# A decoder layer in fp32: the first product of the cross-attention's MLP over both token tiles at once

**Profile.** One profiled execution on the slowest core, in us unless ns is written; L12 is line 12 of the kernel. 1 busy time (PEld: TensorE's weight loads), 2 busy tenths in 40 slices (PEclk: granted clock), 3 DMA queues, 4 the chain that ended last, 5 costly groups with the idle time before them and its releaser, 6 DMA issues.

```text
span 299.8 us, 9750 instructions
## 1 busy us (share of the span) xinstructions
PE 283.1 (94%) x3458; PEld 228.7 (76%) x3470; DVE 224.0 (75%) x423; ACT 237.7 (79%) x641; POOL 173.0 (58%) x368
## 2 busy tenths in 40 slices
PE   7897999999999999999999999999999999999664
PEld 6465777787888887779798888788878877788443
DVE  1149758585765655999948888898687979999994
ACT  0669988977289578999998769997888798698682
POOL 8234058154746691387745584526538878767861
PEclk9999999999999999999999999999999999999999
DMA  7999100000000000000000000000000000010012
GB/s 212 343 366 357 57 1 3 2 0 2 3 3 3 2 2 2 1 2 2 1 21 20 3 2 20 2 4 2 17 3 3 8 12 2 2 38 20 20 52 70
DMA packets 12103, 12.67 MB, mean 42 GB/s; under 512 B 1685, under 2 KB 11289, under 8 KB 12057
## 3 DMA queue, kind: packets, MB, share of 16 engines
q1 hardware_dynamic: 10648, 11.40, 11.6%
q10 hardware_dynamic: 1408, 0.67, 0.8%
HBM read 9.96 MB, written 2.10 MB: 40 GB/s over the span
## 4 chain that ended last, share of the span: by engine, by line
PE 71%; POOL 9%; DVE 7%; issue 6%; DMA 3%; ACT 2%; SPq 1%; DVEq 0%; POOLq 0%; ACTq 0%
PE bank L1947 8%; PE bank L2141 8%; PE bank L2150 7%; PE bank L2029 7%; PE quad L2114 5%; PE bank L2132 5%; PE quad L2008 4%; PE bank L1953 4%; PE quad L2091 3%; PE bank L2041 3%; PE bank L2170 3%; DMA xres<-in_x 3%; PE bank L2189 2%; PE bank L1941 2%; PE bank L1980 2%
## 5 line engine op out<-in xcount | busy, mean ns | idle before, releaser
L964 ACT ACTIVATE c_p<-quad 77x512 f32<-77x512 f32 x64 | 33.8, 596 | 7.3 <-PE quad L2118 7.3
L927 ACT ACTIVATE a_p<-bank 128x512 f32<-128x512 f32 x48 | 27.2, 608 | 7.7 <-PE bank L2029 7.4
L918 ACT ACTIVATE a_sB<-quad,a_nmB 128x256 f32<-128x256 f32 x64 | 29.8, 491 | 4.2 <-DVE a_nmB L1454 4.1
L2141 PE MATMUL bank<-c_y,xw_s 128*128 128x128 f32 x256 | 32.0, 278 | 0.4 <-DVE c_y L1520 0.4
L2141 PEld LDWEIGHTS bank<-c_y,xw_s 128*128 128x128 f32 x256 | 30.1, 192 | 1.4 <-issue 1.0
L2150 PE MATMUL bank<-xw_s,c_h 128*128 128x256 f32 x128 | 30.8, 383 | 0.0
L1501 DVE TENSOR_REDUCE c_nm<-quad 128x16 f32<-128x1232 f32 x16 | 23.0, 1436 | 7.6 <-PE quad L2091 7.3
L2150 PEld LDWEIGHTS bank<-xw_s,c_h 128*128 128x128 f32 x128 | 23.2, 190 | 3.1 <-ACT c_h L973 0.2
L1604 DVE SCALAR_TENSOR_TENSOR f_h<-bank,f_s,fb_s 128x512 f32<-128x512 f32 x28 | 20.4, 743 | 6.9 <-PE bank L2170 4.1
L918 ACT ACTIVATE a_sA<-a_mA,a_nmA 128x128 f32<-128x128 f32 x64 | 25.2, 411 | 0.0
L973 ACT ACTIVATE c_h<-bank,xb_s 128x128 f32<-128x128 f32 x64 | 18.3, 374 | 7.1 <-PE bank L2141 7.1
(11 more groups left out here) (167 smaller groups left out, 778.1 us busy)
## 6 DMA issues: line engine op xcount, KB each, us to landing
out<-f_o SPq DMA_DIRECT2D x16, 128.0 KB, 1.7
xres<-in_x SPq DMA_DIRECT2D x1, 1536.0 KB, 10.0
c_p<-in_wqT SPq DMA_DIRECT2D x2, 512.0 KB, 7.0
c_p<-in_wo SPq DMA_DIRECT2D x1, 1024.0 KB, 9.7
f_h<-in_fw1T SPq DMA_DIRECT2D x1, 1024.0 KB, 12.2
fw_t<-in_fw2T SPq DMA_DIRECT2D x1, 1024.0 KB, 11.2
xw_s<-in_xw SPq DMA_DIRECT2D x2, 512.0 KB, 9.4
fb_s<-in_fb SPq DMA_DIRECT2D x1, 512.0 KB, 6.4
```

Of the source, the lines that this page charges most:

```text
L918: nc.scalar.activation(s[:, r, c, :], scores, ACT.Exp, bias=nm[:, r, c:c + 1], accum_out=a_sum[:, qt, c, r:r + 1]).then_inc(sa.sem["act"], 1)
L927: nc.scalar.activation(dst, src, ACT.Copy).then_inc(sa.sem["act"], 1)
L964: nc.scalar.activation(c_p[0:M, :, qt * P:(qt + 1) * P].rearrange("p (c j g) t -> p c j g t", c=KC, g=Q2)[:, :, j, :, :], quad[0:M, j, :]. ...
L2141: last = mm(bank("xm", f"w1{t}", i)[:, m * P:(m + 1) * P], xw1_s[:, c, m * P:(m + 1) * P], c_y[:, t, c, :], start=c == 0, stop=c == KC - 1)
```

**Timings so far.**

- time, median of 3 runs: 301.73 us (301.10, 301.73, 301.98)
- span of the profiled execution: 299.8 us
- TensorE matmuls busy: 283.1 us (94%), 3458 instructions
- ScalarE busy: 237.7 us (79%), 641 instructions
- VectorE busy: 224.0 us (75%)
- GpSimd busy: 173.0 us (58%)
- share of TensorE in the chain that ended last: 71%
- granted TensorE clock: full in all slices

**Reference program.**

```python
x = x + attn(layernorm(x))               # 8 query heads, 2 kv heads, causal, low-rank k and v
x = x + xattn(layernorm(x), ctx)         # 16 heads over 77 context tokens
x = x + ffn(layernorm(x))                # quantised ("bitlinear") 256 -> 1024 -> 256, gelu

def xattn(x, y):
    ...
    out = softmax(q k^T * scale) v       # [8, 256, 256]
    h = relu(out @ W1 + b1)              # W1 256 x 512
    return h @ W2 + b2                   # W2 512 x 256
```

**Modification.**

`xm_w1(i, n)` is now called for one half n of the hidden features over both token tiles. Its moving operand is `c_y` of both tiles, 256 columns; two output chunks of 128 features by 256 tokens fill the bank. It waits for both tiles of `c_y`. Each ReLU goes over 128x256, two to a bank. `xm_w2(i, t)` waits for all four ReLUs, and the write of `c_y` waits for both halves of the previous batch's first product.

```diff
-            def xm_relu(i, t):
-                act.wait_ge(*xm.after("pe", f"w1{t}", i))
-                act.wait_ge(*xm.after("pe", f"w2{t}", i - 1))
-                for m in range(MC):
-                    nc.scalar.activation(c_h[:, m, t * P:(t + 1) * P], bank("xm", f"w1{t}", i)[:, m * P:(m + 1) * P], ACT.Relu,
+            def xm_relu(i, n):
+
+                act.wait_ge(*xm.after("pe", f"w1{n}", i))
+                for t in range(TT):
+                    act.wait_ge(*xm.after("pe", f"w2{t}", i - 1))
+                for k in range(2):
+                    m = 2 * n + k
+                    nc.scalar.activation(c_h[:, m, :], bank("xm", f"w1{n}", i)[:, k * T:(k + 1) * T], ACT.Relu,
                                          bias=xb1_s[:, m:m + 1]).then_inc(xm.sem["act"], 1)
...
-                dve.wait_ge(*xm.after("pe", f"w1{qt}", i - 1))
+                for n in range(2):
+                    dve.wait_ge(*xm.after("pe", f"w1{n}", i - 1))
...
-            def xm_w1(i, t):
-                free("xm", f"w1{t}", i)
-                pe.wait_ge(*xo.after("dve", f"y{t}", i))
-                for m in range(MC):
+            def xm_w1(i, n):
+
+                free("xm", f"w1{n}", i)
+                for t in range(TT):
+                    pe.wait_ge(*xo.after("dve", f"y{t}", i))
+                for k in range(2):
+                    m = 2 * n + k
                     for c in range(KC):
-                        last = mm(bank("xm", f"w1{t}", i)[:, m * P:(m + 1) * P], xw1_s[:, c, m * P:(m + 1) * P], c_y[:, t, c, :], start=c == 0, stop=c == KC - 1)
+                        last = mm(bank("xm", f"w1{n}", i)[:, k * T:(k + 1) * T], xw1_s[:, c, m * P:(m + 1) * P], c_y[:, :, c, :], start=c == 0, stop=c == KC - 1)
                 last.then_inc(xm.sem["pe"], 1)
...
             def xm_w2(i, t):
                 free("xm", f"w2{t}", i)
-                for m in range(MC):
-                    pe.wait_ge(*xm.after("act", f"relu{t}{m}", i))
+                for n in range(2):
+                    pe.wait_ge(*xm.after("act", f"relu{n}1", i))
```

The steps of all engines stand in a new order as well, with the same steps in it. The start and the end of TensorE's order:

```diff
-        pro.v2.0 pro.k2.0 pro.k0.0 pro.wq0.0 sp.xT.0 pro.wqk0.0 pro.wq1.0 pro.k3.0 pro.wqk1.0 sp.k.0 sp.q.0 sp.v.0
-        sp.xT.1 sa.suA.0 pro.wvo.0 pro.k1.0 sa.suB.0 sp.k.1 sp.q.1 sp.v.1 sp.xT.2 sa.trA1.0 sa.trB3.0 sa.trB0.0
+        pro.k0.0 pro.k2.0 sp.xT.0 pro.wq0.0 pro.wq1.0 pro.wqk0.0 pro.wqk1.0 sp.k.0 sp.q.0 pro.k3.0 sa.suA.0 sp.xT.1
+        pro.wvo.0 sp.k.1 sa.suB.0 pro.v2.0 sa.trA1.0 sp.q.1 sp.xT.2 sa.trB2.0 pro.k1.0 sp.q.2 sa.suA.1 sa.trB0.0
...
-        f1.qT1.5 f1.l1_1.5 f2.hT1.3 xs.kq1.7 xo.pv0.7 f1.l1_2.5 f2.l20.3 f1.l1_3.5 f2.hT0.4 xo.pv1.7 xm.w10.7
-        f1.qT0.6 f2.l21.3 f2.hT1.4 xm.w20.7 f1.l1_0.6 xm.w11.7 f1.l1_1.6 f1.qT1.6 f2.l20.4 xm.w21.7 f1.l1_2.6
-        f1.l1_3.6 f2.hT0.5 f2.l21.4 f1.qT0.7 f2.hT1.5 f1.l1_0.7 f1.l1_1.7 f2.l20.5 f1.qT1.7 f2.hT0.6 f1.l1_3.7
-        f1.l1_2.7 f2.l21.5 f2.hT1.6 f2.l20.6 f2.hT0.7 f2.l21.6 f2.hT1.7 f2.l20.7 f2.l21.7
+        f1.l1_3.5 xs.kq1.7 f1.l1_0.5 xo.pv0.7 f1.qT0.6 f2.hT0.4 xo.pv1.7 f1.l1_2.5 f2.l20.4 f2.l21.4 xm.w10.7 xm.w11.7
+        f1.qT1.6 f1.l1_1.6 f1.l1_0.6 xm.w20.7 f1.l1_2.6 f1.l1_3.6 f2.hT1.5 f2.hT0.5 xm.w21.7 f2.l20.5 f1.qT0.7
+        f2.hT0.6 f1.l1_0.7 f1.l1_1.7 f2.l21.5 f1.qT1.7 f1.l1_3.7 f1.l1_2.7 f2.l20.6 f2.hT1.6 f2.l21.6 f2.hT0.7
+        f2.hT1.7 f2.l20.7 f2.l21.7
```

More of the change, by code:

```diff
@@ L186 @@
+        f2.ms0.7 f2.hr0.7 f2.he0.7 f2.ms1.7 f2.hr1.7 f2.he1.7 f2.hsc1.6 f2.hsc1.7 f2.hsc0.7
     """,
@@ L1120, in _ @@
-            sa_copy(2, "A", 0)
-            xs_mT(0, 1)
-            sa_copy(2, "B", 3)
-            xs_exp(0, 0, 3)
-            xs_exp(0, 0, 0)
+            sa_copy(2, "A", 1)
+            sa_copy(2, "A", 0)
+            sp_xT(4)
+            sa_copy(2, "B", 1)
+            xs_mT(0, 0)
+            sa_copy(2, "B", 2)
+            sa_copy(2, "B", 3)
+            xs_mT(0, 1)
+            sa_copy(2, "B", 0)
             xs_exp(0, 0, 2)
             xs_exp(0, 0, 1)
-            sp_xT(4)
+            xs_exp(0, 0, 0)
@@ L1170, in _ @@
-            so_rd(3)
+            xs_exp(1, 1, 0)
+            sa_exp(3, "A", 3)
+            sp_q(5)
+            sa_exp(3, "A", 2)
+            sa_copy(3, "B", 3)
+            sa_copy(3, "A", 1)
+            sp_v(3)
+            sa_copy(3, "B", 1)
+            f1_qT(0, 0)
+            xs_mT(2, 0)
+            f1_qT(0, 1)
+            sp_k(5)
             sa_copy(3, "A", 0)
-            sp_q(5)
-            xs_exp(2, 0, 2)
             xs_mT(2, 1)
+            sp_xT(6)
             xs_exp(2, 0, 3)
@@ L1225, in _ @@
-            xs_mT(3, 0)
             f1_gelu(1, 0)
             xp_xT(4)
-            xm_relu(2, 1)
+            f1_pre(3)
+            xs_mT(3, 0)
+            f1_gelu(1, 1)
+            sa_copy(5, "B", 1)
+            f2_pre(5)
             xs_exp(3, 0, 2)
+            xs_exp(3, 0, 3)
+            xp_q(4)
             xs_exp(3, 0, 0)
-            xp_q(4)
             xs_exp(3, 0, 1)
-            xs_exp(3, 0, 3)
+            sa_copy(5, "A", 0)
             sa_copy(5, "A", 1)
+            sa_copy(5, "B", 2)
@@ L1252, in _ @@
+            xs_mT(3, 1)
+            sp_v(5)
+            f2_ssq(1, 0)
+            xs_mT(4, 0)
+            so_rd(5)
+            sa_copy(5, "B", 0)
+            xs_exp(3, 1, 0)
+            xs_exp(3, 1, 3)
+            xs_exp(3, 1, 1)
+            xs_exp(3, 1, 2)
+            f2_ssq(1, 1)
+            sp_v(6)
+            sp_xT(7)
             xs_exp(4, 0, 2)
-            sp_v(6)
+            xs_mT(4, 1)
             xs_exp(4, 0, 0)
             xs_exp(4, 0, 3)
-            f2_ssq(1, 1)
-            xs_mT(4, 1)
+            xs_exp(4, 0, 1)
@@ L1308, in _ @@
             xs_exp(5, 1, 2)
+            sa_exp(7, "A", 3)
+            sa_exp(7, "A", 0)
+            sa_exp(7, "A", 2)
             xm_relu(4, 1)
-            f1_qT(3, 0)
-            f1_qT(3, 1)
-            sa_exp(7, "A", 3)
-            f2_hT(2, 1)
-            xp_xT(6)
-            sa_exp(7, "B", 1)
-            sa_exp(7, "B", 2)
+            xp_xT(6)
+            sa_exp(7, "A", 1)
+            f1_qT(3, 1)
+            sa_exp(7, "B", 0)
+            sa_exp(7, "B", 2)
+            sa_exp(7, "B", 3)
@@ L1317, in _ @@
+            xp_q(6)
+            sa_copy(7, "A", 1)
+            sa_exp(7, "B", 1)
+            f1_pre(5)
+            xm_relu(5, 0)
+            sp_v(7)
+            sa_copy(7, "A", 0)
+            f1_gelu(3, 1)
+            f2_hT(2, 1)
+            f1_qT(3, 0)
             f2_hT(2, 0)
-            sa_exp(7, "B", 3)
-            sa_exp(7, "A", 1)
-            xp_q(6)
+            xm_relu(5, 1)
+            f2_ssq(3, 1)
             sa_copy(7, "B", 1)
-            sa_exp(7, "B", 0)
+            sa_copy(7, "B", 0)
@@ L1676, in _ @@
-            xp_ln(0)
-            pro_v(4)
-            sa_mask(2, "A")
-            sa_inv(1, "A")
-            sp_ln(4)
-            sa_inv(1, "B")
-            sa_max(2, "B")
-            sa_max(2, "A")
+            xp_ln(0)
+            sa_inv(1, "B")
+            sa_mask(2, "A")
+            sa_max(2, "A")
+            sa_max(2, "B")
+            pro_v(3)
             so_y(1, 0)
+            so_y(1, 1)
+            sa_inv(2, "B")
+            sp_ln(5)
+            so_resid(1)
             pro_mean()
-            so_y(1, 1)
@@ L1705, in _ @@
-            xs_max(1, 1)
-            xo_T(0, 1)
-            sa_max(3, "B")
-            xo_y(0, 1)
-            xm_resid(0, 0)
+            xo_T(0, 0)
+            xs_max(1, 0)
+            so_y(2, 0)
+            xo_T(0, 1)
+            so_y(2, 1)
+            xs_max(1, 1)
+            xo_y(0, 0)
+            xo_y(0, 1)
+            so_resid(2)
+            sa_max(3, "B")
+            sa_max(3, "A")
+            xp_ln(2)
             pro_v(1)
             sp_ln(6)
-            so_resid(2)
-            xp_ln(2)
+            sa_inv(3, "B")
@@ L1740, in _ @@
             so_y(3, 0)
+            f1_h(0, 2)
+            xm_resid(1, 1)
+            sa_inv(4, "A")
+            so_resid(3)
             sa_inv(4, "B")
+            xp_ln(3)
+            sa_mask(5, "A")
+            xo_y(2, 0)
+            xm_resid(1, 0)
+            f1_ln(1, 0)
+            sa_max(5, "A")
+            f1_ln(1, 1)
             xo_T(2, 1)
-            f1_ln(1, 1)
-            sa_mask(5, "A")
-            so_resid(3)
             f1_q(1, 0)
-            xp_ln(3)
-            sa_inv(4, "A")
-            f1_q(1, 1)
-            sa_max(5, "A")
+            xo_y(2, 1)
             sa_max(5, "B")
@@ L1768, in _ @@
[L1768 to L1776 removed]
+            f1_h(1, 2)
+            xm_resid(2, 1)
+            xs_max(3, 1)
+            f2_hmax(1, 0)
+            sa_inv(5, "B")
+            sa_inv(5, "A")
+            f1_ln(2, 1)
+            xm_resid(2, 0)
+            xs_max(4, 0)
+            f2_hmax(1, 1)
@@ L1824, in _ @@
-            xp_ln(6)
-            xo_y(5, 0)
-            f2_hq(2, 1)
-            f2_out(1, 0)
-            sa_max(7, "B")
-            xo_T(5, 1)
-            xm_resid(4, 1)
-            f1_h(3, 2)
-            f1_ln(4, 1)
```

(236 more changed lines are left out.)

1193 lines of the change are left out of this document (524 added, 669 removed).

**Forecast.** The prediction took TensorE to bound the kernel where the change acts. From 301.7 us it took off 2.4 us for TensorE's stream and added 0.4 us for the end, giving about 299.8 us, range 296.8 to 302.6 us.

**Outcome.** The kernel now needs 0.7% more time.

The changed kernel is slower: 303.40 us median of 4 runs (303.32 to 304.23), against 301.52 us for the kernel before (4 runs, 301.10 to 301.98). The ratio is 1.007, with a 95% interval of 1.0051 to 1.0088. The span of the profiled execution went from 299.8 to 301.5 us.

The account below looks back on a forecast made before the run.

Parts of the forecast that it names:

- TensorE bounds the kernel in the middle, and the wide form saves 2.4 us of its stream: First product, 16 calls: TensorE busy 49.95 of 50 us between 120 and 170 us; halving its instructions gains 2.4 us.
- the range of 0.8 to 4.0 us: First product over 16 calls: sixteen short instructions take 1.78 to 1.98 us, eight wide ones 1.73; the saving lies between.
- ScalarE's wider ReLUs count for nothing: ReLUs on ScalarE: half of 64 go, each remaining twice as wide; ScalarE has slack, so nothing counted beyond easier ordering.
- The reordering of the start I take as neutral.: Start of the kernel: its new order was counted as neither gain nor loss.
- Other batches fill this in the middle.: Middle: a batch's first tile comes about one call, 1.9 us, later, but work of other batches covers it.
- At the end 0.4 us are lost.: End: other batches cannot fill, but the last chain follows the second tile, which waited anyway; 0.4 us lost.
- The strongest way to the other side: Second half: tied tiles stall queues, the 2.4 us are not fully had; 303 us; slower by over 0.3% given 0.16.

**Why the prediction was wrong.**

Predicted were 299.8 us, 2.4 us gained in TensorE's stream and 0.4 us lost at the end (which adds up to 299.7); measured were 303.40 us, against 301.52 before.

The main cause is the new order of the queues. With the first product and its ReLUs put back to one tile at a time, and the new order kept on every engine, the kernel took 305.45 us against 301.46 for the kernel before: the order alone costs 4.0 us (ratio 1.0129, 1.0109 to 1.0149). The wide form brings it from 305.45 to 303.40, a gain of about 2 us. The gain was real and was half of what the order cost.

Step by step:

- *TensorE bounds the kernel in the middle, and the wide form saves 2.4 us of its stream.* The direction was right and the size too large. In one and the same order the 16 calls take 29.33 us from start to next start in the old form and 28.46 us in the wide one: 0.87 us, just inside the range of 0.8 to 4.0 us. The upper part of that range came from the slower calls of 128 columns, which were not slow for their form: the calls of 256 columns spread from 1.73 to 1.92 us as well. That the whole kernel still became about 2 us shorter (2.05 by the medians, 1.8 by the ratios to the kernel before) is partly luck for the prediction: the rest came by ways that it did not count. The Trainium skill, "TensorE: Matmul & The Clock Gate", Part 1, section "Wait — 56ns, not 53.3ns?", gives a fixed cost of about 2.5 ns for each matmul beside its columns, for back-to-back matmuls at the full clock. Over 128 instructions fewer that would be an estimated 0.3 us; these traces have 0.87 us, so by the measurement more than half of the gain in this mixed stream is something else.
- *ScalarE's wider ReLUs count for nothing.* Doubtful. Their busy time fell by 4.9 us, and behind the last `c_y` TensorE waited 0.64 us for the old ReLUs and 0.21 us for the wide ones in the same order. No run separates them from the wide products.
- *"The reordering of the start I take as neutral."* This is the step that failed. It put the order at nothing without a reason and costed the start only, while the order differs to the end: of TensorE's 338 steps 306 stand at another position in the list (a step that was only shifted by its neighbours is counted). The order costs 4.0 us. In the traces 1.3 us of it lie up to the last write of `c_y` and 2.6 us behind it; the first figure holds the variation of the start, up to 0.8 us between executions with the same steps.
- *"Other batches fill this in the middle."* Wrong in an order not made for it. In the kernel before, with four of the eight batches tied and the rest left in its order, the kernel took 311.59 us against 301.38. The lag grew by 0.9 us at batch 1, and by 8.2 us at batch 6, where TensorE waited 2.24 us for `c_y` of the second tile and 2.19 us for the ReLUs, and ran the pair at half clock, 6.72 instead of 3.69 us. A part of this is not the tie's: the ReLUs stood behind a step of ScalarE that itself waited for TensorE. In the changed kernel, with its own order, the longest waits of TensorE in the middle are only 0.8 and 0.4 us, and yet it reaches the last `c_y` only 0.24 us ahead of the kernel before.
- *At the end 0.4 us are lost.* Mis-sized: behind the last `c_y` the changed kernel needs 1.93 us more. The argument was that tile 1 had to wait for its own product anyway. But in this order that product does not hold the end: with the last batch per tile again and the rest of the new order kept up to it, the two second products started 3.22 and 1.03 us earlier, VectorE wrote the residual of tile 1 at 280.19 us all the same, and the kernel still took 303.32 us. Behind the last `c_y` VectorE had 0.5 us more to do than in the kernel before (26.35 against 25.84 us) and stood idle 1.4 us longer.
- *The strongest way to the other side, 303 us from tied tiles stalling the queues in the second half,* came close in time and was given too small a chance. Its mechanism is half right: most of the loss lies in the tail, but the order alone, with the tiles not tied, loses more than the tied kernel.

A rival that the trace suggested is excluded as the main cause. After the change the granted clock was 0.50, 1.2 of 2.4 GHz, for two stretches of 3.4 us in the last 18 us. With idle products added that kept it at 0.999 the kernel took 302.99 us, 0.4 us less, with runs that overlap. So the half clock explains about a quarter of the 1.9 us.

What stays open: which moves in the new order cost the 4.0 us. The order contains the drawing together of the two first products, so what the tie asks of the order and what else changed in it are not told apart. The feed-forward part of batch 5 is later in the new order (its gelu starts 2.45 us later), but batch 6 has made that good. Whether some order of tied tiles keeps the 2 us was not found either. Of three other orders of the changed kernel's tail none was clearly faster (303.32, 305.34 and 310.16 us), and tying the last batch alone in the kernel before cost 3.9 us.

**What to carry to other kernels.**

In a kernel whose engines run fixed, interleaved queues, the order is a part of the change and has to be costed like one: here it took back twice what the better instruction form gave. Measure form and order apart, by running the new order with the old form, before either is kept or dropped. That run also corrects the size of the gain: calls compared across two orders differed by 2.03 us, in the same order by 0.87 us. When a wider operand ties two tiles together, the price is the wait for the second tile where the queue has no other work ahead of it, and every step that the queues must move for it; both were small early and large in the last batches.

**What the runs showed of the hardware.**

- A half clock where waits and not TensorE set the pace was nearly free: 6.8 us at 0.50 near the end cost about 0.4 us. Within a pair of TensorE's own calls it cost in full: the tied first products took 6.72 us at 0.50 and 3.69 us at 1.00.
- The clock fell after some short idles. In the changed kernel it fell behind idles of 1.55 and 0.57 us that stood close together, and again behind one of 3.14 us; in the kernel with four tied batches it fell within an idle of 2.24 us. The Trainium skill, "TensorE: Matmul & The Clock Gate", Part 1, section "What's actually happening", says that the throttled state is the default and that activity releases it. The traces agree: each of these falls stands behind an idle, and work put into the idles kept the clock at 0.999. Not every such idle brought a fall. The new order with the old form had idles of 1.55 and 0.54 us at the same place and kept 1.00 behind them, and the kernel before had idles of 1.39, 1.38, 1.12 and 1.01 us in its last 17 us and kept 1.00 to the end.
- Products of constants that nobody reads, put into idle places, did not delay the real work visibly: the product behind 24 of their instructions started at 293.38 us, and at 293.19 without them, in an execution that was 0.18 us ahead already.
- The start of an execution varies: three kernels with the same steps up to there wrote their first residual at 42.43, 41.92 and 41.61 us. A lead of a few tenths of a us between two traces says little.
